# Column tiles for every matmul, TensorE unrolled, and the eviction in two instructions

## What was changed

Every matmul with 128 stationary columns becomes four, each with 32 of the columns and 32 of the output's partitions. TensorE's instructions for the 64 graphs are written out instead of looped. The eviction of a pair becomes two instructions of one bank each, with a semaphore ahead of each and one behind each, and VectorE waits for the first bank alone before the first two of its four statistics. In the diff, the two new semaphores `a_first` and `a_opened` are declared beside the others.

```diff
@@ -487,10 +489,10 @@
                         layer0_aggr(s + 1)
 
                     done = (p - 1) % PAIRS
-                    if p > 0 or not first:
-                        ve.wait_ge(a_moved, base + p)
                     for part in range(4):
                         if p > 0 or not first:
+                            if part % 2 == 0:
+                                ve.wait_ge(a_opened if part == 0 else a_moved, base + p)
                             take_stats(done, part)
                         if p == 11 and part == 1 and not first:
                             sum_row(s - 1)
@@ -563,11 +565,11 @@
                 if p % HALFP == 0:
 
                     after_earlier(ac, contracted, half_no(s - 1, p // HALFP))
-                ac.wait_ge(a_made, base + (p + 1))
-                r = 2 * TURN[p]
-                ac.activation(a[:, 2 * p:2 * p + 2, :].rearrange("p g x -> p (g x)").rearrange("p (c w e) -> p c e w", c=4, e=2),
-                              ring[:, r:r + 2, :].rearrange("p r x -> p (r x)").rearrange("p (c e w) -> p c e w", c=4, e=2),
-                              ACT.Copy).then_inc(a_moved, 1)
+                for half in range(2):
+                    ac.wait_ge(a_first if half == 0 else a_made, base + (p + 1))
+                    ac.activation(a[:, 2 * p + half, :].rearrange("p (b w e) -> p b e w", b=2, e=2),
+                                  ring[:, 2 * TURN[p] + half, :].rearrange("p (b e w) -> p b e w", b=2, e=2),
+                                  ACT.Copy).then_inc(a_opened if half == 0 else a_moved, 1)
 
             def move_u(copy, done):
                 ac.activation(uv[:, copy, 0, :], misc[:, 3, :], ACT.Identity, bias=b1c[:, :]).then_inc(done, 1)
@@ -661,15 +663,22 @@
 
         @block.tensor
         def _(pe):
+
+            def tiled(to, stationary, moving, start, stop):
+                for c in range(0, 128, 32):
+                    last = pe.matmul(to[c:c + 32, :], stationary[:, c:c + 32], moving, start=start, stop=stop)
+                return last
+
             def products(s, p, base):
                 pe.wait_ge(h_dve, base + (p + 1))
                 pe.wait_ge(h_act, base + (p + 1))
                 after_earlier(pe, a_moved, base + (p + 1 - ring_reuse(p)))
                 for half in range(2):
                     for e in range(UNITS):
-                        last = pe.matmul(ring[:, 2 * TURN[p] + half, HID * e:HID * (e + 1)], h[:, p % HRING, half * UNITS + e, :], w2m[:, :],
-                                         start=True, stop=True)
-                last.then_inc(a_made, 1)
+                        for c in range(0, 128, 32):
+                            last = pe.matmul(ring[c:c + 32, 2 * TURN[p] + half, HID * e:HID * (e + 1)], h[:, p % HRING, half * UNITS + e, c:c + 32], w2m[:, :],
+                                             start=True, stop=True)
+                    last.then_inc(a_first if half == 0 else a_made, 1)
 
             def contract_half(s, half):
                 if half == 0:
@@ -692,7 +701,7 @@
 
                 pe.wait_ge(wn_ready, half_no(s, 1))
                 pe.wait_ge(b2s, 2)
-                pe.matmul(contr[:, 0:HID], wn[:, :, :, :].rearrange("p q c e -> p (q c e)"), b2c[:, :], start=False, stop=True).then_inc(summed, 1)
+                tiled(contr[:, 0:HID], wn[:, :, :, :].rearrange("p q c e -> p (q c e)"), b2c[:, :], False, True).then_inc(summed, 1)
 
             def support(s):
                 pe.wait_ge(xs_ready, s)
@@ -700,20 +709,20 @@
 
                 after_earlier(pe, u_late, s - 1)
                 after_earlier(pe, uv_late, s - 1)
-                pe.matmul(misc[:, 0, :], xs[:, :], ahat_t[:, :], start=True, stop=True).then_inc(supp_made, 1)
+                tiled(misc[:, 0, :], xs[:, :], ahat_t[:, :], True, True).then_inc(supp_made, 1)
 
             def linear(s):
                 pe.wait_ge(supp_moved, s)
-                pe.matmul(misc[:, 1, :], supp_t[:, :], w0t[:, :], start=True, stop=True).then_inc(lin_made, 1)
+                tiled(misc[:, 1, :], supp_t[:, :], w0t[:, :], True, True).then_inc(lin_made, 1)
 
             def transpose_x1(s):
                 pe.wait_ge(x1_ready, s)
-                pe.transpose(misc[:, 2, :], x1s[:, :], ident[:, :]).then_inc(x1t_made, 1)
+                tiled(misc[:, 2, :], x1s[:, :], ident[:, :], True, True).then_inc(x1t_made, 1)
 
             def project(s):
                 pe.wait_ge(x1t_moved, s)
-                pe.matmul(misc[:, 3, :], w1a[:, :], x1t[:, :], start=True, stop=True)
-                pe.matmul(misc[:, 0, :], w1b[:, :], x1t[:, :], start=True, stop=True).then_inc(uv_made, 1)
+                tiled(misc[:, 3, :], w1a[:, :], x1t[:, :], True, True)
+                tiled(misc[:, 0, :], w1b[:, :], x1t[:, :], True, True).then_inc(uv_made, 1)
 
             def iteration(s, first, last):
                 base = (s - 1) * PAIRS if isinstance(s, int) else pe.snap((s - 1) * PAIRS)
@@ -740,10 +749,8 @@
             transpose_x1(1)
             project(1)
             pe.wait_ge(w2s, 6)
-            iteration(1, True, False)
-            with pe.Fori(2, BATCH) as s:
-                iteration(s, False, False)
-            iteration(BATCH, False, True)
+            for s in range(1, BATCH + 1):
+                iteration(s, s == 1, s == BATCH)
             contract_half(BATCH, 1)
             add_b2(BATCH)
```

More of the change, by code:

```diff
@@ L122, in gnn_two_layer_kernel @@
         a_moved = sem("a_moved")
+        a_first = sem("a_first")
+        a_opened = sem("a_opened")
         a_stat = sem("a_stat")
```

## The computation

```python
# x, adj: (64, 128, 128)
A_hat = adj + I;  d = (sum(A_hat, -1) + 1e-6) ** -0.5
x = layernorm(x + relu(einsum(d*A_hat*d, x) @ W0.T + b0))
hi = x @ W1[:H];  hj = x @ W1[H:]
h = relu(hi[:, :, None, :] + hj[:, None, :, :] + b1)
y = einsum('bijk,kl->bijl', h, W2) + b2
y = layernorm(y, gamma, beta)
out = layernorm(x + einsum('bij,bijh->bih', adj, y))
```

## Baseline

| | |
|---|---|
| time, median of three | 2469.41 us |
| profiled execution, its time and its span | 2469.01 us, 2467.0 us |
| TensorE (PE), weight loads (PEld) | 99%, 97% busy |
| VectorE (DVE), ScalarE (ACT), GpSimd (POOL) | 96%, 94%, 32% busy |
| granted TensorE clock | 0.998 |
| instruction queues of DMA | 0.26 MB |

### Its profile

How to read it: one execution, slowest core, us unless ns; L and a number is a source line. 1 busy time by engine, 2 the same in 40 slices (tenths; PEclk the granted TensorE clock), 3 DMA queues, 4 the chain that set the end, 5 groups by cost and what they waited for, 6 DMA issues and landing times.

```text
span 2467.0 us, 93157 instructions
## 1 busy us (share of the span) xinstructions
PE 2436.7 (99%) x33472; PEld 2391.4 (97%) x33472; DVE 2363.9 (96%) x8910; ACT 2323.6 (94%) x5761; POOL 789.7 (32%) x2058
## 2 busy tenths in 40 slices
PE   7999999999999999999999999999999999999997
PEld 6999999999999999999999999999999999999997
DVE  7999999999999999999999999999999999999996
ACT  7999999999999999999999999999999999999996
POOL 2233333332333333323333333233333332333332
PEclk9999999999999999999999999999999999999999
DMA  0000000000000000000000000000000000000000
GB/s 24 6 9 4 9 9 4 9 7 6 9 4 9 9 4 9 8 5 9 4 9 9 4 9 8 5 9 4 9 9 4 9 8 5 9 4 9 9 1 5
DMA packets 38467, 17.64 MB, mean 7 GB/s; under 512 B 4528, under 2 KB 38448, under 8 KB 38448
## 3 DMA queue, kind: packets, MB, share of 16 engines
q1 hardware_dynamic: 37584, 17.06, 2.4%
q10 hardware_dynamic: 864, 0.33, 0.1%
HBM read 13.18 MB, written 4.19 MB: 7 GB/s over the span
## 4 chain that ended last, share of the span: by engine, by line
PE 98%; ACT 1%; issue 0%; DVE 0%; POOL 0%; DMA 0%; SPq 0%; POOLq 0%; DVEq 0%
PE ring L670 74%; PE contr L686 20%; PE contr L695 1%; PE misc L715 1%; PE misc L716 1%; PE misc L707 1%; PE misc L703 1%; ACT a L568 0%; ACT h L559 0%; PE misc L711 0%; DMA betar<-in_beta 0%; SPq L233 0%; DVE h L397 0%; DVE st L405 0%; POOL l0rs L269 0%
## 5 line engine op out<-in xcount | busy, mean ns | idle before, releaser
L670 PE MATMUL ring<-w2m,h 128*128 128x128 f32 x16384 | 1897.8, 276 | 2.4 <-DVE h L397 2.4
L670 PEld LDWEIGHTS ring<-w2m,h 128*128 128x128 f32 x16384 | 1862.5, 192 | 16.0 <-issue 15.8
L405 DVE BATCH_NORM_STATS2 st<-a 128x6 f32<-128x256 f32 x4096 | 1436.1, 410 | 75.2 <-ACT a L568 63.6
L559 ACT ACTIVATE h<-uv 128x128 f32<-128x128 f32 x4096 | 1313.2, 411 | 0.1
L568 ACT ACTIVATE a<-ring 128x1024 f32<-128x1024 f32 x1024 | 1141.4, 1115 | 111.1 <-PE ring L670 111.1
L397 DVE TENSOR_SCALAR h<-uv 128x128 f32<-128x128 f32 x4096 | 953.6, 289 | 2.7 <-ACT uv L576 2.7
L686 PE MATMUL contr<-a,z 128*32 128x128 f32 x16384 | 501.7, 278 | 6.7 <-POOL z L305 6.7
L686 PEld LDWEIGHTS contr<-a,z 128*32 128x32 f32 x16384 | 465.1, 108 | 23.1 <-POOL z L305 6.9
L289 POOL TENSOR_TENSOR nw<-y,var 128x64 f32<-128x64 f32 x128 | 46.0, 360 | 824.1 <-ACT y L594 824.1
L278 POOL TENSOR_SCALAR sq<-st,b2len,sums 128x64 f32<-128x64 f32 x128 | 92.2, 721 | 244.7 <-DVE st L405 244.7
L328 POOL TENSOR_SCALAR eprs<-epmv 128x1 f32<-128x1 f32 x64 | 18.8, 294 | 246.4 <-DVE epmv L451 246.4
(11 more groups left out here) (63 smaller groups left out, 847.8 us busy)
## 6 DMA issues: line engine op xcount, KB each, us to landing
nodes<-in_x SPq DMA_DIRECT2D x64, 64.0 KB, 1.7
adjn<-in_adj SPq DMA_DIRECT2D x64, 64.0 KB, 1.9
adjt<-in_adj_t SPq DMA_DIRECT2D x64, 64.0 KB, 1.8
out<-adjn SPq DMA_DIRECT2D x64, 64.0 KB, 1.6
ident<-in_ident ACTq DMA_DIRECT2D x1, 64.0 KB, 2.1
w0t<-in_w_t ACTq DMA_DIRECT2D x1, 64.0 KB, 2.3
b0r<-in_b ACTq DMA_DIRECT2D x1, 64.0 KB, 2.9
w2raw<-in_w SPq DMA_DIRECT2D x1, 64.0 KB, 2.8
```

The source lines that it names most:

```text
L405: last = ve.bn_stats(st[:, n0:n0 + 2, :].rearrange("p e c -> p (e c)"), a[:, g, 2 * b * HID:2 * b * HID + 2 * HID])
L559: last = ac.activation(h[:, p % HRING, half * UNITS + e, :], uv[:, late, 1, :], ACT.Relu, bias=uv[:, late, 0, i:i + 1])
L670: last = pe.matmul(ring[:, 2 * TURN[p] + half, HID * e:HID * (e + 1)], h[:, p % HRING, half * UNITS + e, :], w2m[:, :], start=True, stop=True)
```

## Timing with the edit

Slower: a run takes 2.8% more time than it did.

The changed kernel took 2536.89 us (median of four, 2533.16 to 2545.5) against 2469.49 us: a ratio of 1.0279, with a 95% interval of 1.0252 to 1.0306. It is 67 us slower.

What follows compares the result with a forecast made beforehand. TensorE, busy for 99% of the span, was taken as the bound. The terms +33 -25 -6 came to about nothing, a few microseconds more: 2473 us, with 2420 to 2550 us as the range.

Steps and rivals of the forecast that it cites:

- the named risk: TensorE's instructions, about 3.4 times as many, all fetched once instead of repeated; a stall would bring 2550 us or more; outside the sum.
- the price of a tile: In TensorE's products, a tiled product costs 1 to 3 ns more per former record, +16 to +50 us over 16,384 records.
- The end of the loop: In TensorE's loop over graphs, 80 records across its end took 0.1 us more; removing the loop gives -6 us.
- The divided eviction: On ScalarE, a few hundredths of a microsecond more per pair; VectorE begins earlier; neither is on the path.
- The change of shape saved: Around each of 128 contractions, 0.3 us goes: -38 us at most, perhaps half; -25 in the sum.
- The strongest way to faster: Tiles stream 128 columns as densely as before; the whole 45 us is kept, 2425 us, where VectorE takes over.

## Afterwards

### Why the prediction was right in direction and wrong in the sum

The main cause of the loss is the fetch of TensorE's instructions. Four tiles for each product raise its matmul records from 33,472 to 84,992 and with the loop gone the instruction bytes fetched go from 0.20 to 10.96 MB. In tiled stretches TensorE uses up a 16 KB block in 3.5 us, and the fetch of the next takes some 3.7 us; at 434 of 627 block ends between 60 and 2400 us of the span TensorE stands with nothing to issue. The trace shows 50.6 us idle there where it was never idle before, and counted from start to start, which also catches what the records' modelled ends hide, the gaps are worth 135 us (363 matmuls that begin over 0.15 us behind the one before, each less the usual 27 ns). The time rose by 67, so everything else fell by some 68 us. Three runs frame this. With TensorE written out but its matmuls whole, 4.37 MB were fetched and the kernel took 2469.31 us, the time before. With seven of sixteen pairs tiled and written out, 7.32 MB were fetched and it took 2461.41 us, 0.3% faster than before. With all tiled and the eviction whole, 10.96 MB were fetched and it took 2566.63 us. Tiles are not dearer by themselves; what rises from run to run is the rate at which instructions are needed.

Point by point:

- The forecast leaned to slower (0.46) with 2473 us as the likeliest and 2420 to 2550 as the range. 2536.89 us lies in the range, but in the part that only the named risk explained. The sum itself was 64 us off. That it leaned to slower was luck: the term that made the sum come out above the time before, the price of a tile, had the wrong sign.
- The step that failed is the price of a tiled product. It was taken from the contraction, 113 to 115 ns for four tiles against 112 ns whole, and put at +16 to +50 us, +33 in the sum. Tiled products without gaps stand 27.3 ns apart, 109 ns for four, so over 16,384 former records the term is about -44 us (16,384 times 2.7 ns). It had the wrong sign. The contraction is no stand-in: it reads `a` at every second element and its neighbours had another shape; in the changed kernel too, where everything is tiled, its records start 28.7 ns apart and those of the products 27.3, gaps over 0.15 us left out. Which of its differences does it was not tried.
- The risk of instructions being fetched once instead of repeated was named, with 2550 us or more, and left out of the sum. This is the term that decided. The need could have been reckoned, 64 graphs of tiled instructions being some 11 MB or 4.3 bytes per nanosecond; what the fetch can deliver could not, as the kernel before fetched 0.20 MB in all. The number of instructions was put at 3.4 times; it is 2.5 times, since the contraction was tiled already.
- The end of the loop was worth -6 us in the sum and 0 in truth: written out alone, the kernel took 2469.31 us, and the 80 records across the place took 9.04 us where they had taken 9.03 in the loop. Those records follow a contraction, so the 0.1 us above 8.94 belongs to the change of shape, from 32-column to 128-column matmuls, and not to the loop.
- The divided eviction was called harmless, and it is: alone it gave 2466.14 us, a ratio of 0.9987 (0.9977 to 0.9996). With it undivided, the tiled kernel took 2566.63 us instead of 2536.89. The trace has those 30 us in the gaps of the fetch and not in waits for ScalarE, and why is open.
- The change of shape saved was -25 us in the sum, though half of the 38 us given as the most is 19. In the changed kernel it comes out near that: of the 68 us that everything but the gaps saved, the cheaper tiles take 44, and 24 are left for the changes of shape and the small matmuls, an estimate by subtraction. The kernel with seven tiled pairs fits less well. It drops two of four changes in each graph (-12 us by that estimate) and makes 7,168 former records 2.7 ns cheaper (-19 us), the gaps left in it are worth some 15 us by the same count, and yet it gained only 7.7 us. What took the other 8 us or so was not found.
- The strongest way to faster, tiles as dense as whole products and 2425 us, had its first half right. It failed on the fetch. Without the 135 us of gaps the changed kernel would take some 2400 us, an estimate; no such kernel was tried.

Open: why the fetch of a block takes about 3.7 us. It is not bandwidth, as a packet is under way for 1.06 of them. The rest is 1.2 us from the end of a block to the start of the packet and 1.4 us from its landing to the first instruction of the next block, and what happens in them the trace does not show. Nor does every block bring a gap: from 617.8 to 635.7 us the changed kernel ran five blocks without one. Where whole matmuls stand between the tiles, the packet starts earlier, 0.8 us behind the end of a block in the dense stretches of the kernel with seven tiled pairs, and most gaps are gone.

### What to carry to other kernels

Before making a matmul four, count the bytes of instructions that the engine will need per microsecond, and look at the instruction queue's line and at idle time beside "issue": here one block of 16 KB per 9.2 us was free, one per 5.5 us on the mean of the run nearly so, and where a block ran out in 3.5 us throughout, one per 3.7 to 3.8 us was the limit. Tile only some stretches and leave whole matmuls between them: with seven of sixteen pairs tiled, dense stretches of several blocks ran without a gap. A loop whose body is too large to be kept is worse than no loop: with seven pairs tiled it took 2651.18 us against 2461.41 written out, and with all tiled 3087.81 against 2536.89, 3 and 9 us a turn.

### What the runs showed of the hardware that was not expected

- A loop body of about 67 KB (33,472 / 64 = 523 matmul records and as many loads a graph, at 64 bytes, the few others left out) was kept: 0.20 MB were fetched in the whole run. One of about 116 KB was not: 9.34 MB, against 7.32 MB for the same matmuls written out. The Trainium skill ("Runtime: NRT & Kernel Launch", instruction fetch mechanics) gives TensorE's instruction memory as 128 KiB and warns that a taken branch whose target is not in the current window of two pages stalls on the fetch. The trace agrees on the stall for the 116 KB body (2.17 us idle at a turn), but not for the 67 KB body, which is over two blocks of 16 KiB as well and turned without one. By the size on that page, an estimate would have let the 116 KB body stay, and the measurement decides against it.
- The stall at a turn is paid twice. With seven pairs tiled in the loop, after 2.2 us without work the granted clock was 0.58 on the mean of 3 us and 0.85 on that of the next 3, so for a part of them at 1.2 instead of 2.4 GHz, and 64 whole records took 8.9 us (139 ns each) instead of 7.2. With the longer stalls of the changed kernel in a loop (4.09 and 2.39 us idle) it was 0.50, the lower level, on the mean of the 5 us behind them.
- Four tiles of 32 columns stream slightly faster than one matmul of 128: 109 ns against 112 in float32 with 128 moving columns, for each of the two records that a whole matmul leaves.
- The fetch ran no more than a part of a block ahead. Through stretches of whole matmuls, where the fetch of a block is over long before it is needed, no second one was fetched in advance: packets and blocks of 256 instructions kept the same count, to within one, in every written-out kernel.
